# Rescaling of the pending sums: from GpSimd to the vector engine

**Profiler page.** How to read it: one execution, slowest core, us unless ns; L and a number is a source line. 1 busy time by engine, 2 the same in 40 slices (tenths; PEclk the granted TensorE clock), 3 DMA queues, 4 the chain that set the end, 5 groups by cost and what they waited for, 6 DMA issues and landing times. The chain is left out here.

```text
span 2219.7 us, 19304 instructions
## 1 busy us (share of the span) xinstructions
PE 1581.7 (71%) x4898; PEld 935.8 (42%) x4902; DVE 1448.6 (65%) x2896; ACT 786.1 (35%) x1864; POOL 856.7 (39%) x1297
## 2 busy tenths in 40 slices
PE   6657877867667777776577777676777787627745
PEld 2235545643244555442355555432454554302222
DVE  4777677527657777337766775257577675369977
ACT  4532322246312222245322222364122231446533
POOL 1455454102355455204644552023556453005522
PEclk9878978889788888888788888897888888858977
DMA  3000000011100000001000000011000000100000
GB/s 114 29 20 0 1 1 1 1 38 38 38 1 1 1 1 0 19 29 48 19 1 1 0 1 1 19 57 38 0 1 1 1 1 1 68 3 0 0 0 19
DMA packets 11579, 34.06 MB, mean 15 GB/s; under 512 B 1864, under 2 KB 5328, under 8 KB 10448
## 3 DMA queue, kind: packets, MB, share of 16 engines
q1 hardware_dynamic: 11472, 32.84, 4.4%
HBM read 31.78 MB, written 1.05 MB: 15 GB/s over the span
## 5 line engine op out<-in xcount | busy, mean ns | idle before, releaser
L812 DVE SCALAR_TENSOR_TENSOR V<-V,vec 128x512 f32<-128x512 f32 x288 | 269.6, 950 | 103.6 <-ACT V L647 91.9
L382 PE MATMUL psum<-xT,wall 128*128 128x512 f32 x512 | 261.4, 657 | 71.9 <-ACT V L647 48.6
L423 PE MATMUL psum<-KQ,K 128*128 128x256 f32 x640 | 297.0, 583 | 5.4 <-ACT scr L674 4.1
L482 PE MATMUL psum<-scr,VT 128*128 128x128 f32 (+3 forms) x768 | 195.2, 366 | 84.4 <-issue 40.6
L935 DVE TENSOR_TENSOR RP<-RP,psum 128x128 f32<-128x128 f32 (+3 forms) x312 | 115.1, 404 | 181.7 <-PE psum L482 180.0
L423 PEld LDWEIGHTS psum<-KQ,K 128*128 128x128 f32 x640 | 164.3, 285 | 84.5 <-ACT scr L674 32.1
L382 PEld LDWEIGHTS psum<-xT,wall 128*128 128x128 f32 x512 | 102.3, 207 | 217.1 <-issue 104.3
L482 PEld LDWEIGHTS psum<-scr,VT 128*128 128x128 f32 x768 | 122.1, 209 | 143.1 <-issue 93.8
L448 PE MATMUL psum<-cst,V 128*128 128x128 f32 x320 | 89.1, 310 | 121.7 <-DVE V L894 85.9
L685 ACT COPY VT<-psum 128x128 f32<-128x128 f32 x320 | 78.9, 270 | 269.6 <-PE psum L448 268.6
L884 DVE TENSOR_TENSOR PD<-scr,W 128x96 f32<-128x96 f32 (+2 forms) x384 | 152.5, 397 | 13.2
(11 more groups left out here) (224 smaller groups left out, 3220.5 us busy)
## 6 DMA issues: line engine op xcount, KB each, us to landing
wall<-in_wall SPq DMA_DIRECT2D x32, 512.0 KB, 3.6
wall<-in_wg SPq DMA_DIRECT2D x4, 1024.0 KB, 4.8
wall<-in_wo SPq DMA_DIRECT2D x4, 1024.0 KB, 4.8
x<-in_x SPq DMA_DIRECT2D x1, 1024.0 KB, 5.6
V<-in_xT SPq DMA_DIRECT2D x1, 1024.0 KB, 7.4
f_w<-in_w1T SPq DMA_DIRECT2D x1, 1024.0 KB, 5.6
f_w<-in_w2T SPq DMA_DIRECT2D x1, 1024.0 KB, 7.7
f_w<-in_w3T SPq DMA_DIRECT2D x1, 1024.0 KB, 10.2
```

The source lines that it names most:

```text
L382: mm = pe.matmul(PJ[j % 4][:, :], wall[:, hl % HALF, mat, kt, :], xc[:, kt, :], start=(kt == 0), stop=(kt == KT - 1))
L423: pe.matmul(out, kk, qq, start=True, stop=True).then_inc(q["gram_done"], 1)
L482: pe.matmul(out, VT[:, s % RV, :], rhs, start=True, stop=True, skip_group_check=True)\
L812: ins = dve.scalar_tensor_tensor(out=cv[i % 2], in0=raw[i % 2][:, B * k:B * k + CW], scalar=vec[:, g, hl, TAPS * mat + k:TAPS * mat + k + ...
```

**Old kernel.**

| | before |
|---|---|
| time, median of 3 runs (lowest, highest) | 2222.9 us (2219.52, 2223.72) |
| the profiled execution: its time, its span | 2223.86 us, 2219.7 us |
| busy TensorE matmul / vector / ScalarE / GpSimd | 1581.7 / 1448.6 / 786.1 / 856.7 us |
| granted TensorE clock, mean | 0.838 |
| rescale on GpSimd (L1142) | 52 instructions, 119.8 us busy |
| merges taken by the vector engine (L935) | 312 instructions, 115.1 us busy, 181.7 us idle before them |

**Reference program.**

```python
def step(St, inp):
    kt, qt, vt, at, bt = inp
    Sk = jnp.einsum('bhij,bhj->bhi', St, kt)
    err = Sk - vt
    Sn = at[..., None] * St - (bt[..., None] * err)[..., None] * kt[:, :, None, :]
    ot = jnp.einsum('bhij,bhj->bhi', Sn, qt)
    return (Sn, ot)
```

**Modification.**

`rescale` is taken out of GpSimd's program, and the vector engine's program runs it in the same group n, after the first half's end products, the takes of second merge halves and the products for the outputs of the group before, and ahead of the second half's solve. The wait of the merge takers on `rescaled` stays.

```diff
             if mid in RESCALED:
-                wait("rescaled", RESCALED[mid])
+                dve.wait_ge(q["rescaled"], upto("rescaled", r) + RESCALED[mid])
                 dve.tensor_tensor(dst, dst, src, ALU.add).then_inc(signal, 1)
...
+        def rescale(mid):
+            m = lowbit(mid)
+            par = mid - m
+            if par:
+                wait("merged", last_step(par) + 1)
+            t = free(tot[m][:, par // m:par // m + 1, :], 0, [[0, 2], [0, m], [1, NB]])
+            reg = RP[:, :, mid:mid + m, :]
+            dve.tensor_tensor(reg, reg, t, ALU.mult).then_inc(q["rescaled"], 1)
...
             if n:
                 shift_outputs(n - 1)
                 weigh_outputs(n - 1)
+            mid = 8 * (n + 1)
+            if mid in RESCALED:
+                rescale(mid)
             wait("v4_ready", n + 1)
             solve4(n, 1)
-            mid = 8 * (n + 1)
...
-        RESCALE = rescaled_mids(ch)
-
-        def rescale(mid):
-
-            m = lowbit(mid)
-            par = mid - m
-            if par:
-                wait("merged", last_step(par) + 1)
-            reg = RP[:, :, mid:mid + m, :].rearrange(...)
-            t = free(tot[m][:, par // m:par // m + 1, :], 0, [[0, 2], [0, m], [1, NB]])
-            pool.tensor_tensor(reg, reg, t, ALU.mult).then_inc(q["rescaled"], 1)
...
         for n in range(N8):
-            mid = 8 * (n + 1)
-            if mid in RESCALE:
-                rescale(mid)
             if n + 1 < N8:
                 mask_merges(AHEAD[n])
```

More of the change, by code:

```diff
@@ L1130, in pending @@
             pool.tensor_tensor(w, w, PO[:, 0, :], ALU.add).then_inc(q["pold_ready"], 1)
-        RESCALE = rescaled_mids(ch)
-        def rescale(mid):
-            m = lowbit(mid)
-            par = mid - m
-            if par:
-                wait("merged", last_step(par) + 1)
-            reg = RP[:, :, mid:mid + m, :].rearrange("p k s b -> p k (s b)").rearrange("p k (s b) -> p k s b", b=NB)
-            t = free(tot[m][:, par // m:par // m + 1, :], 0, [[0, 2], [0, m], [1, NB]])
-            pool.tensor_tensor(reg, reg, t, ALU.mult).then_inc(q["rescaled"], 1)
         def mask_merges(js):
```

**After the run.** Change in run time: -2.9%.

| | before | after |
|---|---|---|
| time, median of 4 runs (lowest, highest) | 2223.3 us (2219.5, 2224.1) | 2159.8 us (2156.3, 2161.7) |
| ratio to before, 95% interval | | 0.9712 (0.9699 to 0.9724) |
| profiled span | 2219.7 us | 2158.9 us |
| busy, vector engine / GpSimd | 1448.6 / 856.7 us | 1421.4 / 791.7 us |
| the rescales | GpSimd, 119.8 us | vector engine, 67.9 us |

The kernel became 63.5 us faster. The vector engine took over 68 us of work and is busy 27 us *less*: instructions that GpSimd's rescale had held up are no longer held up.

A forecast was written before the change was run, and what follows sets the result against it. The prediction saw no engine full, but each group of eight time steps as one chain through the vector engine and TensorE. Gains of 62 us, less 12 us for other stalls and waits, gave 2172 us (2145 to 2200 in 8 of 10).

The forecast's parts named there:

- Main cause: First half's solve, on the path: ending GpSimd's rescale stalls saves about 1.0, 2.0, 4.3, 8.6 us for 8, 16, 32, 64 steps.
- It stands where the vector engine has slack ... Small blocks' rescales vanish there: Before the second half's solve: products ready at 1676.2, TensorE asks at 1678.9, so small blocks' added vector work costs nothing.
- The larger blocks' cost: Vector engine's rescales of 32 and 64 steps mostly don't vanish in slack: 2.3 and about 4.4 us each.
- Blocks of 8 steps: Their moved rescales give 1.0 us each; those waiting for a parent block nothing, since the vector engine idles afterwards.
- GpSimd's terms for 16, 32 and 64 steps: Stalls of the first half's solve taken away per block: about 2.0, 4.3 and 8.6 us.
- The 12 us taken off for other stalls and waits: Other GpSimd work, begun earlier, stalls the vector engine in places left free, and other waits close in: 12 us less gain.
- the sum without the deduction: Gain over two rounds of each kind, 20 us per second-chunk round and 11 us per first-chunk round: 62 us.
- The rival: Added 60 us of vector work collides with GpSimd's pending sums and products, bare on the path: about 2240 us; slower 0.07.

**Why the prediction came out right, and where its terms were off.**

- **Main cause: right.** The prediction said that GpSimd's rescale costs time although nothing waits for it, as it stops vector instructions of the first half's solve. A 128x64 instruction of 0.22 us lasted 8.79 us beside GpSimd's 8.89 us rescale; such excess over the usual time of an instruction adds up to 96.6 us. With the rescale left out of both engines the kernel took 2128.0 us against 2222.7 us before, so on GpSimd it cost 95 us. On the vector engine it costs 32 us of its 68 (2159.8 against 2128.0 us). The difference is the gain of 63.5 us. With both engines doing it the kernel took 2255.7 us: all 95 us came back. They aren't all stalls, as the third point says.
- **"Stops" is measured, not assumed.** Fills of GpSimd that read nothing from SBUF left less than 2 us of excess where the rescale left 96.6. The Trainium skill, page "SBUF — State Buffer", section "SBUF: two separate sides", says that the two engines share one pair of ports as an exclusive lock for a whole instruction, and that a vector instruction with two SBUF inputs contends only with a GpSimd operation that reads SBUF. By that rule the fills should not stop it, and the traces agree.
- **A second price of the old place was missed.** The prediction took the stall for the whole cost on GpSimd. Fills of about the rescales' length in the old place, with no stall, took 2204.4 us; behind the pending sums 2172.3 us. GpSimd's own queue was near the path all along. Before, it barely showed (7.6 us of waits); that the stalls kept the vector engine back as well, so that stalls and delay ran side by side, is my reading. They share the 95 us: about 45 for the delay, about 50 for the stalls (2255.7 us with a multiplication on GpSimd in the old place, 2204.4 with the fills). Had the change only ended the stalls and left GpSimd as busy, about 45 of the 63.5 us would not have come.
- **The step that failed: "It stands where the vector engine has slack ... Small blocks' rescales vanish there".** It failed for the blocks of 16 steps. Their 2.7 us of slack were read in a stretch in which the granted TensorE clock was 0.51. After the change TensorE did the same products at a clock of 1.00, in 3.20 us of busy time for 5.87, and waited 2.20 us for the vector engine. Over the 14 groups with such a block, the stretch from TensorE's output products to its next transposes is 13 us longer with the rescale than with none (73.1 against 59.7 us), where the prediction let nothing show. That it is no worse is owed to the place: ahead of the first half's solve the same rescales cost 30 us more (2190.2 us), all but those of 8-step blocks that wait for a 16-step parent having been moved there.
- **The larger blocks' cost was put too high.** The sum let 22.6 us of the new work show (2.3 for each of six 32-step blocks, 4.4 for each of two of 64). The same stretch of these eight groups grew by 10 us (51.0 against 40.6). With 13 for the blocks of 16 steps and 3 for those of 8, such stretches hold 26 of the 32 us that the rescales cost in all.
- **Blocks of 8 steps: right.** Those of groups 0, 4, 8 and 12 were put at 1.0 us each, 14 us; put back on GpSimd they cost 17 us. Those that wait for a parent block were put at nothing; put back, 2 us. GpSimd's terms for 16, 32 and 64 steps weren't tested by themselves.
- **The 12 us taken off for other stalls and waits: the stalls came, the deduction wasn't needed.** Under GpSimd's products of keys and queries the excess on the recurrence's vector instructions rose from about 23 to 43 us. But the 95 and 32 us measured hold such effects already, and the sum without the deduction, 62 us, is about the measured gain. That is luck: two terms were low and cancel, the cost on GpSimd (62 + 22.6 = 85 us reckoned, 95 measured) and that on the vector engine (22.6, 32).
- **The rival** (the 60 us of added vector work bare on the path, nothing gained: 2240 us) did not come: 32 of the 68 us of that work show.

**What to carry to other kernels.**

Look for instructions whose mean is far above their best time; an engine can be stopped with no wait on record, by an engine for which nobody waits. Before moving work into slack, look at the clock of the stretch in which the slack was read: slack behind a TensorE at half clock can go when TensorE idles less ahead of it, as it did here. And to price a piece of work on an engine, leave it out of both engines and put it on both: four times tell whether the two prices add. Such a price holds everything that the work delays; to part a stall from a delay, occupy the engine with something that doesn't stall, ahead of its other work and behind it.

**What the runs showed of the hardware.**

- The stall works in both directions. While the vector engine ran its 4.54 us rescale, three products of GpSimd (128x192, 128x128 and 128x64), 1.3 us together elsewhere, took 5.46 us. Timeline of the kernel after:

```profile
1653.90 5.46 POOL L1113 TENSOR_TENSOR scr<-K,KQ 128x192 f32<-128x192 f32 x3 [0.17 <-PE psum L415]
...
1654.65 4.54 DVE L947 TENSOR_TENSOR RP<-RP,tot 128x4096 f32<-128x4096 f32 x1
```

- A vector instruction with one operand in PSUM isn't held up: the second half's first product (L869, 0.41 us) and the output products (L912, 0.42 us; L913, 0.55 us) have the same mean in both kernels, and L913 stays between 547 and 549 ns in all 64 places, one of them beside GpSimd's products (0.55 us from 1624.14, they from 1624.17).
- The same multiplication of 128x4096 values takes 8.9 us on GpSimd and 4.6 us on the vector engine; over all 52 rescales 119.8 and 67.9 us.
